# Row maxima of a causal attention: scores of two heads issued in pairs to the two halves of TensorE's rows

### Which function is being tuned?

```python
scores = jnp.einsum('bhqd,bhkd->bhqk', q, k) / np.sqrt(HD)
scores = jnp.where(causal, -jnp.inf, scores)
attn_w = jax.nn.softmax(scores, axis=-1)
...
h = silu((x @ w1.T) * s1) * ((x @ w2.T) * s2)      # 128 -> 512
h = gelu((h @ h1.T) * sh1)                         # 512 -> 512
h = gelu((h @ h2.T) * sh2)                         # 512 -> 512
return (h @ w3.T) * s3                             # 512 -> 128
```

### What does the change do?

Two heads' operands lie on two halves of the partitions, rows 0 to 47 and rows 64 to 111. `load_paired_stacks` fills them, with twelve transfers a group, each half as large. `qs` and `ks` hold a group as 2 halves x 2 heads.

Scores of a group come in three rounds. Rounds 0 and 1 (`r < 2`) issue the tiles 512, 384 and 128 wide of two heads, one of each half, as neighbours (`x` = 0, 1), into two banks each; round 2 issues the 256 wide tiles of all four heads into the first two banks. There are four score banks (`SB`), and three for the MLP (`MB`), whose outputs go round these three. A bank is free when the output three places before has been evicted (`free_bank`).

The MLP's 44 products of a row (`unit`) are dealt out to the four groups, eleven each, as 4, 4 and 3 ahead of the rounds (`FROM`). The first eight products of the second layer are reordered (`FIRST_PAIR`). The transposes of row i - 1 (`turned`) come in row i, ahead of its first round, and VectorE's split of them behind that round; `mx` is doubled for this. VectorE does its four multiplications in the first group. `GX` is written by ScalarE, with Copy and a scale. All loops over rows are unrolled. The lines taken out, which the listing above shows, and lines without weight are left out here:

```diff
...
+def load_paired_stacks(sp, Pd, row, first, qs, ks, loaded, D):
...
+    for at, terms in RUNS:
+        for side, dst in ((0, qs), (1, ks)):
+            for x in range(2):
+                sp.dma_start(dst[64 * x + at * D:64 * x + (at + terms) * D],
+                             run_of(Pd, row, side, terms, slice(first + 2 * x, first + 2 * x + 2))).then_inc(loaded, 16)
...
+    F, MB = 4, 3
...
+    PAIRED = 2 * LOADS
+    ROUNDS, SB = 3, 4
+    UNITS, FROM = 2 * F + 2 * F * F + F, (0, 4, 8, 11)
+    FIRST_PAIR = ((0, 0), (0, 1), (0, 2), (1, 0), (1, 1), (1, 2), (0, 3), (1, 3))
+    OUTPUTS, ACTED = 4 * F + 1, 3 * F + 1
...
+        U = sems(nc, ctx, "mxu", "far top", SB)
+        M = sems(nc, ctx, "gm", "made acted gated")
...
+        ps = ctx.enter_context(nc.psum_tensor("mx_ps", [128, SB, T], F32))
+        sums = ctx.enter_context(nc.sbuf_tensor("mx_sums", [128, SB, T], F32))
+        mps = ctx.enter_context(nc.psum_tensor("gm_ps", [128, MB, T], F32))
...
+        qs = ctx.enter_context(nc.sbuf_tensor("mx_qs", [128, GROUPS, 2, T], BF16))
+        ks = ctx.enter_context(nc.sbuf_tensor("mx_ks", [128, GROUPS, 2, T], BF16))
+        mx = ctx.enter_context(nc.sbuf_tensor("mx_mx", [128, 2, NB, H], F32))
...
+        def use(i, g, r, bank):
...
+            return (i * GROUPS + g) * (ROUNDS if bank < 2 else 2) + r
...
+        def made(i, n):
+            return OUTPUTS * i + n + 1
...
+        def acted(i, n):
...
+            return ACTED * i + (n // 2 if n < 2 * F else n - F) + 1
...
+        def by_vector(n):
+            return n < 2 * F and n % 2 == 1
...
+        def bank_of(i, n):
+            return (OUTPUTS * i + n) % MB
...
+            for i in range(B):
...
+                    if i:
+                        for bank in range(SB):
+                            sp.wait_ge(U["far"][bank], use(i - 1, g + 1, 0, bank))
+                    load_paired_stacks(sp, Pd, i, g * GH, qs[:, g], ks[:, g], G[g], D)
...
+            def free_bank(i, n):
...
+                at = OUTPUTS * i + n - MB
+                if at >= 0:
+                    if by_vector(at % OUTPUTS):
+                        pe.wait_ge(M["gated"], F * (at // OUTPUTS) + at % OUTPUTS // 2 + 1)
+                    else:
+                        pe.wait_ge(M["acted"], acted(at // OUTPUTS, at % OUTPUTS))
+                return mps[:, bank_of(i, n), :]
...
+            def unit(i, u):
...
+                if u < 2 * F:
+                    f = u // 2
+                    pe.matmul(free_bank(i, u), W(("w1", "w2")[u % 2])[:, f * 128:(f + 1) * 128], XN[:, row(i)],
+                              start=True, stop=True).then_inc(M["made"], 1)
...
+                layer, v = divmod(u - 2 * F, F * F)
+                if layer < 2:
+                    f, j = FIRST_PAIR[v] if layer == 0 and v < 2 * F else divmod(v, F)
+                    n = (2 + layer) * F + f
+                    at = free_bank(i, n) if j == 0 else mps[:, bank_of(i, n), :]
+                    if layer == 0:
+                        pe.wait_ge(M["gated"], F * i + j + 1)
+                    else:
+                        pe.wait_ge(M["acted"], acted(i, 2 * F + j))
+                    last = pe.matmul(at, W(("h1", "h2")[layer])[:, j * 512 + f * 128:j * 512 + (f + 1) * 128],
+                                     (h0, h1)[layer][:, j, :], start=(j == 0), stop=(j == F - 1))
...
+                    n, j = 4 * F, v
+                    at = free_bank(i, n) if j == 0 else mps[:, bank_of(i, n), :]
+                    pe.wait_ge(M["acted"], acted(i, 3 * F + j))
+                    last = pe.matmul(at, W("w3")[:, j * C:(j + 1) * C], h2[:, j, :], start=(j == 0), stop=(j == F - 1))
+                if j == F - 1:
+                    last.then_inc(M["made"], 1)
...
+            def score(g, x, y, jq, bank, at):
+                rows, n = slice(64 * x, 64 * x + R), 128 * (jq + 1)
+                return pe.matmul(ps[:, bank, at:at + n], qs[rows, g, y, jq * 128:(jq + 1) * 128], ks[rows, g, y, 0:n],
+                                 start=True, stop=True)
...
+            def scores(i, g, r):
+                if r == 0:
+                    pe.wait_ge(G[g], PAIRED * (i + 1))
+                for bank in range(SB if r < 2 else 2):
+                    if use(i, g, r, bank):
+                        pe.wait_ge(U["top"][bank], use(i, g, r, bank))
+                if r < 2:
+                    for x in range(2):
+                        score(g, x, r, 3, x, 0).then_inc(U["far"][x], 1)
+                    for x in range(2):
+                        score(g, x, r, 2, 2 + x, 0)
+                    for x in range(2):
+                        score(g, x, r, 0, 2 + x, 384).then_inc(U["far"][2 + x], 1)
+                else:
+                    for x in range(2):
+                        score(g, x, 0, 1, x, 0)
+                    for x in range(2):
+                        score(g, x, 1, 1, x, 256).then_inc(U["far"][x], 1)
...
+            def turned(i):
+                for bank in range(SB):
+                    pe.wait_ge(U["top"][bank], uses(i + 1, bank))
+                if i:
+                    pe.wait_ge(S["mid"], i)
...
+                    last = pe.transpose(tps[:, j * 128:(j + 1) * 128], mx[:, i % 2, j, :], cst("ident"))
...
+            for i in range(B):
+                for g in range(GROUPS):
+                    for r in range(ROUNDS):
+                        for u in range(FROM[r], FROM[r + 1]):
+                            unit(i, UNITS // GROUPS * g + u)
+                        if i and g == 0 and r == 0:
+                            turned(i - 1)
+                        scores(i, g, r)
+            turned(B - 1)
...
+            def top(i, h, jq, bank, at):
+                n = 128 * (jq + 1)
+                return v.tensor_tensor_reduce(out=sums[:, bank, at:at + n], in0=ps[:, bank, at:at + n],
+                                              in1=K["w2f"]("down")[:, T - n:T], scale=-1.0, scalar=3.0e38,
+                                              op0=ALU.add, op1=ALU.min, accum_out=mx[:, i % 2, jq, h:h + 1])
...
+            def tops(i, g, r):
+                h = g * GH
+                if r < 2:
+                    for x in range(2):
+                        v.wait_ge(U["far"][x], use(i, g, r, x) + 1)
...
+                        top(i, h + 2 * x + r, 3, x, 0).then_inc(U["top"][x], 1)
+                    for x in range(2):
+                        v.wait_ge(U["far"][2 + x], use(i, g, r, 2 + x) + 1)
...
+                        top(i, h + 2 * x + r, 2, 2 + x, 0)
+                        top(i, h + 2 * x + r, 0, 2 + x, 384).then_inc(U["top"][2 + x], 1)
+                else:
+                    for x in range(2):
+                        v.wait_ge(U["far"][x], use(i, g, r, x) + 1)
...
+                        top(i, h + 2 * x, 1, x, 0)
+                        top(i, h + 2 * x + 1, 1, x, 256).then_inc(U["top"][x], 1)
...
+            def gated(i, f):
+                v.wait_ge(M["made"], made(i, 2 * f + 1))
+                v.wait_ge(M["acted"], acted(i, 2 * f))
+                if i:
+                    v.wait_ge(M["made"], made(i - 1, 3 * F - 1))
+                v.scalar_tensor_tensor(out=h0[:, f, :], in0=mps[:, bank_of(i, 2 * f + 1), :], scalar=W("s2")[:, f:f + 1],
+                                       in1=h1[:, f, :], op0=ALU.mult, op1=ALU.mult).then_inc(M["gated"], 1)
...
+            def split(i):
...
+                if i:
+                    v.wait_ge(S["stored"], 16 * i)
...
+            for i in range(B):
+                for g in range(GROUPS):
+                    for r in range(ROUNDS):
+                        if g == 0 and r < 2:
+                            gated(i, 2 * r)
+                            gated(i, 2 * r + 1)
+                        if i >= 2 and g == 0 and r == 0:
+                            v.wait_ge(S["tps"], i - 1)
+                        tops(i, g, r)
+                        if i and g == 0 and r == 0:
+                            split(i - 1)
...
+            def store(i):
...
+            for i in range(B):
+                for f in range(F):
+                    act.wait_ge(M["made"], made(i, 2 * f))
+                    if i:
+                        act.wait_ge(M["made"], made(i - 1, 4 * F - 1))
+                    act.activation(h1[:, f, :], mps[:, bank_of(i, 2 * f), :], ACT.Silu,
+                                   scale=W("s1")[:, f:f + 1]).then_inc(M["acted"], 1)
+                if i:
+                    store(i - 1)
+                for layer, (dst, sc) in enumerate(((h1, "sh1"), (h2, "sh2"))):
+                    for f in range(F):
+                        act.wait_ge(M["made"], made(i, (2 + layer) * F + f))
+                        if i and layer == 1:
+                            act.wait_ge(M["made"], made(i - 1, 4 * F))
+                        act.activation(dst[:, f, :], mps[:, bank_of(i, (2 + layer) * F + f), :], ACT.Gelu,
+                                       scale=W(sc)[:, f:f + 1]).then_inc(M["acted"], 1)
```

(47 more changed lines are left out.)

27 lines of the change are left out of this document (6 added, 21 removed).

### What does the profiler show before the change?

How to read it: one execution, slowest core, us unless ns; L and a number is a source line. 1 busy time by engine, 2 the same in 40 slices (tenths; PEclk the granted TensorE clock), 3 DMA queues, 4 the chain that set the end, 5 groups by cost and what they waited for, 6 DMA issues and landing times. The chain is left out here.

```text
span 3016.3 us, 37549 instructions
## 1 busy us (share of the span) xinstructions
PE 2424.1 (80%) x10280; PEld 1059.8 (35%) x10280; DVE 2173.8 (72%) x5978; ACT 1702.1 (56%) x3085; POOL 1015.0 (34%) x979
## 2 busy tenths in 40 slices
PE   6665477885869989769999989967778888868887
PEld 2211266662334434333333333323331111224443
DVE  6999589994676665455555646668659999667776
ACT  4454344543646666441211248855569999777775
POOL 0222589981334544140000024400020000038886
PEclk8777567767879999889999999989889999989999
DMA  3112676415456655331011113300031111011110
GB/s 127 56 56 70 154 134 110 89 25 141 136 154 136 118 114 110 110 110 32 27 32 31 28 43 94 84 4 0 0 110 42 44 44 44 22 34 35 38 39 25
DMA packets 295990, 211.39 MB, mean 70 GB/s; under 512 B 155336, under 2 KB 263800, under 8 KB 295160
## 3 DMA queue, kind: packets, MB, share of 16 engines
q1 hardware_dynamic: 257840, 191.80, 24.1%
q0 software_dynamic: 19712, 14.96, 3.8%
q10 hardware_dynamic: 18256, 2.52, 0.5%
HBM read 136.18 MB, written 62.52 MB: 66 GB/s over the span
## 5 line engine op out<-in xcount | busy, mean ns | idle before, releaser
L3125 ACT ACTIVATE ca_pw<-ca_ps,ca_mx 128x512 f32<-128x512 f32 x512 | 342.7, 934 | 9.3 <-DVE ca_mx L3161 9.3
L2999 DVE CUSTOM_DVE_ANT_0 mx_sums<-mx_ps,w_w2f 128x512 f32<-128x512 f32 (+3 forms) x512 | 220.3, 486 | 156.7 <-PE mx_ps L2977 156.7
L3161 DVE TENSOR_REDUCE ca_mx<-ca_ps 128x1 f32<-128x512 f32 x512 | 311.0, 673 | 1.2 <-PE ca_ps L3091 1.2
L2956 PE MATMUL gm_ps<-gm_h,w_w2f 128*128 128x512 f32 x512 | 245.4, 612 | 0.0
L3125 ACT ACTIVATION_READ_ACCUMULATOR ca_pw<-ca_ps,ca_mx 128x1 f32 x512 | 232.0, 453 | 0.0
L3091 PE MATMUL ca_ps<-qs,ks 128*128 128x512 bf16 x512 | 175.7, 395 | 50.3 <-ACT ca_pw L3125 33.4
L2694 ACT ACTIVATE ta_pw<-ta_ps,w_cst 128x1280 f32<-128x1280 f32 x128 | 168.0, 1322 | 44.4 <-PE ta_ps L2574 30.9
L3031 ACT ACTIVATE gm_h<-gm_ps,w_w2f 128x512 f32<-128x512 f32 x64 | 44.0, 688 | 253.1 <-PE gm_ps L2956 253.1
L2420 ACT ACTIVATE at_pw<-at_ps 128x1280 f32<-128x1280 f32 x128 | 154.8, 1236 | 27.6 <-PE at_ps L2385 27.6
L2826 DVE TENSOR_TENSOR ta_pw<-ta_pw,w_cst 128x384 f32<-128x384 f32 x128 | 70.5, 551 | 128.6 <-ACT ta_pw L2694 100.7
L2739 POOL DMA_INDIRECT Acc<-XN,f_idx x64 | 105.5, 1648 | 157.7 <-DVE XN L2797 143.0
(11 more groups left out here) (578 smaller groups left out, 6278.4 us busy)
## 6 DMA issues: line engine op xcount, KB each, us to landing
Pd<-s_p SPq DMA_DIRECT2D x48, 384.0 KB, 2.9
ex_w<-e_w SPq DMA_DIRECT2D x48, 256.0 KB
Qd<-rp_q SPq DMA_DIRECT2D x4, 2048.0 KB, 9.6
ss_ellb<-Rd SPq DMA_DIRECT2D x32, 256.0 KB
qs<-Pd SPq DMA_DIRECT2D x32, 192.0 KB
ks<-Pd SPq DMA_DIRECT2D x32, 192.0 KB
Pd<-cs_p SPq DMA_DIRECT2D x16, 384.0 KB
GX<-Qd SPq DMA_DIRECT2D x44, 128.0 KB
```

Source lines behind the costliest of these rows:

```text
L2956: last = pe.matmul(mps[:, f, :], W(("h1", "h2")[n - 2])[:, j * 512 + f * 128:j * 512 + (f + 1) * 128], src[:, j, :], start=(j == 0), stop= ...
L2999: last = v.tensor_tensor_reduce(out=sums[:, u, at:at + n], in0=ps[:, u, at:at + n], in1=K["w2f"]("down")[:, T - n:T], scale=-1.0, scalar=3 ...
L3125: act.activation(pw[:, h % BUF, jk, :], ps[:, (h * NB + jk) % BANKS, :], ACT.Exp, bias=mx[:, h % H, jk:jk + 1], accum_out=z[:, h % H, jk:j ...
L3161: v.tensor_reduce(mx[:, h % H, jk:jk + 1], ps[:, q % BANKS, :], AX.X, ALU.max, negate=True).then_inc(S["top"], 1)
```

### How long did it take before?

| what | value |
|---|---|
| median of 3 runs | 3019.08 us (3019.06 to 3020.13) |
| profiled execution: span | 3016.3 us |
| the stage: first score to last transposes | 1332.47 to 1769.33 us, 436.8 us |
| one row of the stage | 53.3 to 56.6 us |
| TensorE busy in a row of 53.3 us | 51.7 us |
| VectorE, ScalarE busy in that row | 32.3 us, 10.8 us |

### What was predicted before the run?

TensorE was taken to set the pace. A row of 37.6 + 8.0 + 0.5 = 46.1 us, 46.9 with the wait, gave a gain of 62.3: 3019.1 - 62.3 = 2957 us, range 2947 to 2988.

### Faster or slower?

The kernel now needs 2.2% less time.

The changed kernel takes 2951.57 us (median of 4 runs, 2945.62 to 2954.15) against 3019.23 us of the kernel before beside it: a ratio of 0.9775, 95% interval 0.9763 to 0.9787. That is 67.7 us less; 62 were forecast, and the range was 2947 to 2988.

The account below looks back on a forecast made before the run.

Parts of the forecast that it names:

- a row, seven times: Steady row of the changed stage: 37.6 + 8.0 + 0.5 = 46.1 us, with the wait 46.9.
- the wait at u8: TensorE waits 0.8 us at MLP product u8 in rows 1 to 7 for the gate freeing its bank.
- lower bound: Score pairs: two halves cost as one; a row's scores take 8.0 instead of 13.6 us, a gain of 5.6.
- estimate of 1.75: Score pairs: each doubling yields 1.75, not 2; a row about 0.6 us longer, the result some 5 us later.
- the rival of the halves in turn: Score pairs: halves stream one after the other, 1.10 us more in each of 32 groups, 35 us; 2992 us; 8%.
- Fewer blocks and the row's end: Score rounds pay 0.21 us each to go in and out; at row end the 1.6 us wait and clock drop go.
- the walk: Step-by-step timing of row i from its first pass: u8's bank free at 9.45 us, TensorE there at 8.8.
- The rival of VectorE holding up the first group: Each row's first group: the u8 wait grows to 2.0 us and the clock may fall; 2988 us; 14%.
- The loads: Stage start: twelfth transfer issued at 1331.2, first score 3.6 us later at 1334.8; hidden in steady rows.
- Copy: GX on ScalarE: about 0.69 us a row, no table load of its own; otherwise up to 1.3 us a row.
- Unrolling: Seven more copies of a row's instructions: costed at nothing, saving no visible time.
- The lower clock: TensorE too idle, half of each row at the lower clock: 20 us more a row, 3115 us; 4%.

Follow-up runs that it names:

- the row-end run: Kernel before, unrolled, with GX written by ScalarE (Copy with a scale) instead of VectorE: 3005.3 us, ratio 0.9960, rows of 52.64 us.

### Why was the prediction right, point by point?

Its sum against the trace, from the first load on:

| term | forecast, us | measured, us |
|---|---|---|
| first load to first score | 7.85 | 5.99 (1324.09 to 1330.08) |
| first score to row 1's first pass | 42.2 | 42.1 (to 1372.21) |
| a row, seven times | 46.9 | 46.71 |
| the wait at u8 in it | 0.8 | 0.53 |
| last round to last transposes | 1.7 | 1.8 |
| first load to last transposes | 380.1 | 376.9 |

**Pairs.** The lower bound was right. The two halves together cost one: pairs start within 0.02 us of each other, and without the halves the columns take double. From the blocks without their tail of 0.09, 0.88 against 0.45 us, the factor is 1.96. The estimate of 1.75 that the prediction drew from the page "TensorE: Matmul & The Clock Gate" of the Trainium skill, Part 3 (Measured speedup vs the span model), does not agree with this trace, and the 5 us that hung on it did not come; the model in the same section, which adds about 4 ns for each further tile, does agree with the 3 or 4 ns measured here. What the rival of the halves in turn would have cost, the run with pairs on the same rows measured: 31 us, where 35 were forecast.

**Fewer blocks and the row's end.** From the undisturbed row of before to the changed kernel on the same rows it is 53.3 - 50.5 = 2.8 us: four blocks less at 0.30 (0.31 by the run with more blocks) and the 1.6 us wait for GX. This split is a sum that comes out, not a run for each part: moving the row's end alone took 0.7 us off a row (53.3 to 52.6), and the rest came with the new order as a whole. The clock's falls cost another 1.4 us a row on average (the seven distances from 1386.1 to 1769.3 average 54.7, against 53.3); they went with the wait, in the row-end run too, where nothing else was changed.

**The wait at u8** was where the walk put it and behind what it named: the gate behind the splits. It measured 0.53 us where the sum had 0.8; the walk's own times, 9.45 less 8.8, give 0.65. The rival of VectorE holding up the first group is this wait at half a microsecond; with more blocks, where TensorE comes to round 1 sooner, another wait for VectorE of 1.3 us took its place, and even that did not drop the clock in the rows of 49.98 us. The page "TensorEngine Tiling (Array Packing)" of the Trainium skill, Performance Considerations (PSUM Bottleneck), agrees with the trace in that VectorE was what TensorE waited for; but these 0.5 us went with the split later, though VectorE read PSUM no less, so here they were a matter of order.

**The loads** are the term that was mis-sized. I carried the 3.6 us from the sixth issue to the first score over to the twelfth, as if it were a fixed time for landing. The twelfth was issued at 1328.5 or so, as forecast 4.3 us after the first, but the score came 1.3 us after the end of that issue and not three. The trace's records of the landings say why. In the kernel before, the four groups' issues end 2.3, 4.6, 6.9 and 9.2 us after the first issue, and the last landings on record come at 5.4, 9.6, 13.2 and 15.9: a group takes 2.3 us to issue and lands 4.2, 3.6 and 2.8 us after the one before, so the landings fall ever further behind. The 3.2 us were the first of that backlog. In the changed kernel a group takes 4.7 us to issue, the first three end at 4.7, 9.4 and 14.1, and their last landings come at 5.9, 10.7 and 15.4, each 1.3 us behind. That there the issues set the start, as the prediction took it, the run with 24 loads shows (4.7 us later, 4.4 expected). That it is not the other half of the partitions shows the run with all loads to rows 0 to 47: 6.04 us.

**Copy** needs no table load here: two loads a row, as before. **Unrolling** was rightly costed at nothing (0.9995). **The lower clock**, the rival with the dearest price, did not come: the granted clock is 1.00 in the rows shown, and 1.00 over the first row too.

**The range.** The sum's lower end is given as 2949 and the range's as 2947; from its own terms (2957 less 5.6 and 1.0) it is 2950. The measured 2951.6 lies above all three, by less than the runs' spread of 8.5 us, so that it lies inside is not a fine test; the rows and the stage are.

**What was not forecast:** nothing in the stage of the changed kernel over 2 us. That the whole time moved 5 us more than the sum is 3.2 us of the table and, for the rest, the other stages; which of them, no run settles, as they moved by as much without any change.

### What carries over to other kernels?

Where an operand has at most 64 rows and two independent products are at hand, put them on the two halves of the rows, as neighbours. With 48 rows and each pair in two banks, as here (other ways were not tried), the columns then cost half, as long as another engine's work fits into the shorter time. Count the blocks, too: each change between products of the full and of the half array cost 0.2 us here and 0.1 of tail, so few long blocks beat many short ones. Look at what holds the first product of the next round before counting busy time: 1.6 us of one instruction in the wrong place cost nearly as much again through the clock (1.4 us a row). And before you carry a time "from the last load to the first use" over to another number of loads, see whether the landings keep up with the issues.

### What did the runs show of the hardware?

A pair on two halves starts 3 or 4 ns apart by the records and loses next to nothing: 0.54 instead of 0.97 us for 2048 columns. A block of bf16 products on half the rows between fp32 products on all of them costs 0.30 us beyond its columns, whatever is in it (0.31 measured by cutting blocks in two); whether the number of rows or the type makes it is not separated. Issues of transfers on SP's queue follow each other in 0.38 to 0.40 us on average, whether they are of 8 to 24, 16 to 48 or 32 to 96 KB. With the largest, a group of 384 KB landed 2.8 to 4.2 us after the one before, slower than the 2.3 us of its issues; with the middle ones, issued in 4.7 us a group, the landings stayed 1.3 us behind. The granted clock fell to the lower level (1.2 GHz) after four of seven row ends with a wait of 1.6 us, after four of seven with one of 1.5 us in the unrolled kernel, and after the waits of 2.2 and 5.1 us for the first loads; it fell in no row with one of 0.5 or 1.3 us.
